# A linear-attention and top-2 expert kernel: when GpSimd issues its indirect writes among the inverses, which slot's product goes first, and ScalarE's order in the first chunk

### Which function is being tuned?

```python
def step(carry, qkv):                      # for each token, in order
    A, M = carry
    q, k, v = qkv
    s_t = sum(k * q)
    u = k / (norm(k) + EPS)
    Au = A @ u
    denom = 1.0 + sum(u * Au)
    A = A - outer(Au, Au) / denom          # A starts as the identity
    M = M + outer(v, s_t * Au / denom)
    return (A, M), M @ q

xn = layernorm(x)
attn = scan(step, xn @ Wq.T + bq, xn @ Wk.T + bk, xn @ Wv.T + bv) @ Wo.T + bo
gate = softmax(xn @ Wg + bg)               # top 2 of 8, made to sum to 1
ffn = sum over the two experts e of gate_e * (xn @ We[e].T + be[e])
out = x + attn + ffn
```

### What does the change do?

Four things change. Among products that could begin at the same time, `turns_of` now takes those of even slots first, and only then those with the most work left. GpSimd sends 20 tiles (instead of 8) before the first second-round staging, then one tile (instead of two) after each staged high part, none after a low part; what is left, with the tails and the dense gates, comes in one piece right behind the last X product of the first round. ScalarE copies the first chunk's transposes before it takes the square root and normalises the second chunk. `xn_ready` is now counted in halves of a chunk, and TensorE's transposes wait for the half they read.

```diff
@@ turns_of
-        could = [(begin(s), -left[s], s) for s, plan in enumerate(plans) if at[s] < len(plan) and begin(s) is not None]
-        time, _, s = min(could)
+        could = [(begin(s), s % 2, -left[s], s) for s, plan in enumerate(plans) if at[s] < len(plan) and begin(s) is not None]
+        time, _, _, s = min(could)
@@ GpSimd, send
-                pool.wait_ge(xn_ready, k + 1)
+                pool.wait_ge(xn_ready, 2 * (k + 1))
@@ GpSimd, inverses
-            send_more(0, 8)
-            sent = 8
+            sent = 20
+            send_more(0, sent)
+            round_one = max(i for i, (s, n, step, it) in enumerate(turns) if n == 0 and step == "X" and it == nit_of(s, 0) - 1)
             for i, (s, n, step, it) in enumerate(turns):
                 staged = 0
...
                         stage_low(q, HALVES)
                         staged += 1
-                if staged and sent < 2 * QT_TILES:
-                    send_more(sent, sent + 2)
-                    sent += 2
-                    if sent == 2 * QT_TILES:
-                        send_tails()
-                        dense_gates()
+                if step == "T" and staged and n == 0 and sent < 2 * QT_TILES:
+                    send_more(sent, sent + 1)
+                    sent += 1
+                if i == round_one:
+                    send_more(sent, 2 * QT_TILES)
+                    sent = 2 * QT_TILES
+                    send_tails()
+                    dense_gates()
@@ ScalarE, normalise
-                ins.then_inc(xn_ready, 1)
+                    if t % 2:
+                        ins.then_inc(xn_ready, 1)
@@ ScalarE, first chunks
-            for g in range(2):
-                sqrt_var(g)
-                normalise(g)
+            sqrt_var(0)
+            normalise(0)
             keep_x(0)
+            sqrt_var(1)
+            normalise(1)
             sqrt_var(2)
@@ TensorE
             def x_transpose(g):
-                pe.wait_ge(xn_ready, g + 1)
                 for h in range(2):
+                    pe.wait_ge(xn_ready, 2 * g + h + 1)
```

### Where does the old version spend its time?

The page is one execution under the profiler, slowest core; times in us unless marked ns, Lnnn a source line. Parts: engine busy times, 40 slices in busy tenths (PEclk is TensorE's granted clock), DMA queues, the critical chain, the costliest instruction groups (busy, mean ns, idle before and its releaser), DMA issues. The chain is left out here.

```text
span 850.5 us, 16613 instructions
## 1 busy us (share of the span) xinstructions
PE 720.0 (85%) x5389; PEld 607.9 (71%) x5389; DVE 496.6 (58%) x1150; ACT 411.1 (48%) x921; POOL 480.0 (56%) x546
## 2 busy tenths in 40 slices
PE   4989889669994079899999899699898996999994
PEld 2667656559973079789887666588786664999994
DVE  5889777895684036496679920233499202556663
ACT  5777686456493026995035454322154454333331
POOL 3006777667888751300238777443077776678775
PEclk9999999899997589999969999799699998999998
DMA  9404543112222700000045666300056664799996
GB/s 294 167 25 143 164 162 131 38 45 101 89 93 77 205 6 1 1 2 2 15 126 174 187 199 198 100 1 0 1 151 176 200 204 137 251 312 301 323 313 211
DMA packets 90750, 113.24 MB, mean 133 GB/s; under 512 B 8908, under 2 KB 79160, under 8 KB 90424
## 3 DMA queue, kind: packets, MB, share of 16 engines
q1 hardware_dynamic: 76856, 74.43, 29.9%
q0 software_dynamic: 13824, 37.91, 12.3%
HBM read 59.71 MB, written 52.59 MB: 132 GB/s over the span
## 5 line engine op out<-in xcount | busy, mean ns | idle before, releaser
L850 POOL DMA_INDIRECT ys<-xs x144 | 152.8, 1061 | 77.6 <-ACT xs L962 43.8
L1773 PE MATMUL pYb<-we_sb,xsT 128*128 x576 | 149.3, 399 | 8.1 <-issue 5.3
L717 POOL DMA_INDIRECT rows<-ring,place x128 | 126.4, 987 | 43.2 <-issue 41.7
L1773 PEld LDWEIGHTS pYb<-we_sb,xsT 128*128 128x128 f32 x576 | 101.5, 194 | 39.1 <-issue 28.4
L1407 DVE SCALAR_TENSOR_TENSOR Vr<-bank,twoI 128x512 f16<-128x512 f32 x123 | 75.6, 682 | 55.6 <-PE bank L1695 40.9
L962 ACT ACTIVATE xs<-pYb,xs 128x256 f32<-128x256 f32 x144 | 60.5, 472 | 92.8 <-PE pYb L1773 91.1
L1597 PE MATMUL qb<-wq,qx 128*128 128x392 f32 x256 | 89.2, 498 | 3.7 <-DVE qkv L1209 3.7
L1693 PE MATMUL bank<-Xr,Sr 128*128 128x128 f16 x492 | 52.6, 229 | 43.6 <-POOL Sl L735 38.6
L1597 PEld LDWEIGHTS qb<-wq,qx 128*128 128x128 f32 x256 | 47.4, 192 | 37.2 <-issue 5.6
L1693 PEld LDWEIGHTS bank<-Xr,Sr 128*128 128x128 f16 x492 | 35.7, 103 | 50.6 <-issue 39.0
L962 ACT ACTIVATE Xr<-bank 128x512 f16<-128x512 f32 x100 | 57.4, 600 | 23.9 <-PE bank L1706 21.4
(11 more groups left out here) (245 smaller groups left out, 1673.0 us busy)
## 6 DMA issues: line engine op xcount, KB each, us to landing
xs<-rows SPq DMA_DIRECT2D x144, 129.0 KB
yin<-ys SPq DMA_DIRECT2D x32, 512.0 KB, 5.7
ring<-in_x SPq DMA_DIRECT2D x16, 512.0 KB, 8.8
xin<-in_x SPq DMA_DIRECT2D x16, 512.0 KB, 6.5
out<-obuf SPq DMA_DIRECT2D x16, 512.0 KB, 3.4
v_dram<-qkv SPq DMA_DIRECT2D x16, 256.0 KB, 2.6
vin<-v_dram SPq DMA_DIRECT2D x16, 256.0 KB, 6.3
ys<-xs POOLq DMA_INDIRECT x144, 3.1
```

Of the source, the lines that this page charges most:

```text
L717: gp.indirect_dma_start(rows[r], bass.IndirectOffsetOnAxis(ap=place[:, q, r, t:t + 1], axis=0), ring[q % 3][:, t, columns(r)], None).then_ ...
L850: gp.indirect_dma_start(ys[r], bass.IndirectOffsetOnAxis(ap=xs[slot][:, t, id_of(r)].bitcast(I32), axis=0), xs[slot][:, t, x_of(r)], None) ...
L1773: ins = mm(pYs[n % 2][:, t], xsT[n % 2][:, t, c], we_sb[:, c, bass.ds(at, D)], start=(c == 0), stop=(c == DC - 1))
```

### How fast was the old version?

| | |
|---|---|
| median of 3 runs | 855.49 us (854.9 to 858.69) |
| the profiled execution's own time | 852.28 us |
| its span | 850.5 us |
| busy: PE / PEld / DVE / ACT / POOL | 720.0 / 607.9 / 496.6 / 411.1 / 480.0 us |
| mean granted TensorE clock | 0.934 of full speed |

### Did it help?

The edit cost 1.0% of the run time.

The changed kernel took 865.17 us (median of 4 runs, 862.35 to 866.71) against 855.19 us before: a ratio of 1.0104, 95% interval [1.0064, 1.0144], so about 1% slower. The profiled execution took 862.35 us with a span of 860.6 us.

What follows compares the result with a forecast made beforehand. The prediction took GpSimd's end of its writes and memsets, near 311 us, as the bound. It summed 23 - 5 + 0.5 = 18.5 us of gain, to 837 us, range 825 to 849.

Steps and rivals of the forecast that it cites:

- GpSimd's end: In the inverses: GpSimd, its work unchanged, still finishes all writes and its two memsets near 311 us.
- The 38.6 us that TensorE waited for Sl: TensorE's idle time before two second-round low parts Sl: claimed to go, as these are staged before remaining writes, tails, gates.
- the third round could begin up to 23 us earlier: Third round of the inverses: first low part, before at 335.7 us, follows GpSimd's end near 311; at most some 23 gained.
- The odd slots' products left over at GpSimd's end: In the inverses: odd slots' products still behind a waiting even slot at 311 us give back about 5 us of gain.
- The late Sr: First second-round Sr moves from 201.2 to about 233 us; even slots want theirs near 220; about 12 us lost there.
- The strongest way to the other side: Even slots meet late Sr and late third round, odd work behind: 12 and 30 us idle, low clock, 860 us; slower 0.05.
- The first chunk: Its copies to qx move before the second normalisation; L1597's products still follow the second chunk's transposes: about 0.5 us gained.

### Why was the prediction wrong?

A gain to 837 us was forecast, with a 5% chance of slower; the kernel became 1% slower, 865.17 us against 855.19 us.

**The main cause is the even-slots-first priority.** Alone, on the kernel before, it gave a ratio of 1.0091 [1.0066, 1.0116], as much loss as the whole change (1.0104). The whole change without it took 829.89 us, ratio 0.97: the rest of the change, GpSimd's new order above all, is worth 3%, and the priority throws that and 1% more away.

**How it loses.** In the list that `turns_of` draws up, the priority moves the packing of slot 0's half blocks for the third round to turn 183, while the odd slots' second round starts at turn 198; without it all packing stands at turns 250 to 265, as the second round ends. (The turns follow from `turns_of` and the kernel's text.) Packing needs GpSimd to have sent all writes and tails and cleared the ring, which it had done at 313.3 us here and between 308.7 and 318.5 us in the other kernels measured. ScalarE reaches the packing at 291 us and waits 18.4 and then 3.1 us there; TensorE waits 20.0 us behind it; and the odd slots' whole second round, which could have run meanwhile, comes after. With the packing and the third round put behind the second round of all slots, still even slots first, and 8 tiles instead of 20 sent ahead, the kernel took 830.27 us, ratio 0.9723. The same GpSimd order without the priority took 828.92 us, ratio 0.9689, so there the priority costs next to nothing by itself; it costs by where it puts the work that waits for GpSimd. Holding the third round back did not suffice where 20 tiles were sent ahead: ratio 0.9971, against 0.97 without the priority. In that kernel the even slots still ask for their Sr before it is staged (25.6 us of waits against 13.0), and the trace has a longer stretch at a low clock (last section); how the difference divides between these was not measured.

**GpSimd's end: right.** The prediction put it near 311 us, because GpSimd's work stays the same; the ring was clear at 313.3 us.

**The 38.6 us that TensorE waited for Sl: right.** They are gone. That the third round could begin up to 23 us earlier was right too, but in the changed kernel only for the two slots packed first: theirs came at 314.3 and 322.3 us, the other six from 373.2 us. Without the priority the first low part came at 312.4 us instead of 335.7, the last at 332.0, and the kernel took 829.89 us.

**The odd slots' products left over at GpSimd's end, put at 5 us: the step that failed.** The prediction took 23 us of gain from the earlier third round and gave back 5 for odd slots' products still standing behind a waiting even slot. From the cleared ring to VectorE's second copy behind the inverses took 132.9 us with the priority and 96.2 us without it, 36.7 us more. With 36.7 in place of 5, the prediction's own sum for the inverses, 23 - 5 = 18 us gained, becomes 13.7 us lost. The traces show the inverses ending 15.3 us later; the rest goes with the ring, clear 1.9 us later than in the kernel without the priority. The mechanism had been named, and taken for a remainder where it was a whole round. Counting in the list how many turns stand behind the first packing (the odd slots' second round, from turn 198) would have shown it.

**The late Sr, put at 12 us: too small, and it did not matter here.** The prediction named it and left it out of its sum, as GpSimd's end was the bound. The first Sr came at 233.0 us as forecast (233), but TensorE asked first for slot 2's, which is staged third, and from 215.8 us on; it waited 23.9 us there. Sending 8 tiles instead of 20 ahead cut all waits for Sr from 25.6 to 7.4 us, and the longest wait at the packing grew from 20.0 to 32.4 us: 863.39 us, ratio 1.009, no gain that the intervals show. Only with the third round held back did the number of tiles ahead count: ratio 0.9971 [0.9931, 1.0011] with 20, 0.9723 [0.9679, 0.9767] with 8.

**The strongest way to the other side was close.** As its main rival the prediction named even slots that reach both the late Sr and the late third round with most odd work queued behind them: 12 and 30 us of idle time in place of 38.6, and 860 us. The run shows 25.6 and 24.2 us, and 865 us. Its 5% was far too little: the list's order, which decides it, can be worked out from the kernel's text.

**The first chunk: a size of no effect.** ScalarE's new order there was put at 0.5 us. The projections began 1.04 us earlier (15.65 against 16.69 us), but by GpSimd's first copies for the inverses near 159 us only 0.12 us were left (159.31 against 159.43). It was not run alone.

### What carries over to other kernels?

When several in-order engines follow one list, a priority for some of the work also brings forward its waits for outside events, and everything behind them in the list stands still. Before changing the priority, mark in the list each turn that needs a late event (here the buffer cleared at 313 us) and see that all work that doesn't need it stands ahead. And a wait that ends before such an event costs only what the event doesn't absorb: here taking 18 us off TensorE's waits for Sr changed nothing that the intervals show until the packing stood later in the list.

### What did the runs show of the hardware?

Near the end of the inverses the granted TensorE clock fell to 0.50 (1.2 GHz) in all eight traced kernels, though TensorE was busy for 3.2 us or more of each stretch of 4 us just before. By the same stretches, and so as an estimate, it fell 6 to 9 us before VectorE's second copy behind the inverses in seven of them, and 33 us before it in the kernel with 20 tiles ahead and the third round held back. Windows of that kernel (window, length, busy us of PE, PEld, DVE, ACT and POOL with counts, then PEclk, DMA share, GB/s):

```profile
390.00:400.00 10.00, 10.00 (x75) 8.58 (x74) 8.04 (x15) 0.00 (x0) 0.00 (x0) 1.00 0.01 2
400.00:410.00 10.00, 9.18 (x88) 7.81 (x86) 3.92 (x7) 3.80 (x8) 0.00 (x0) 0.70 0.01 2
410.00:420.00 10.00, 10.00 (x33) 7.12 (x32) 4.46 (x8) 0.00 (x0) 0.00 (x0) 0.50 0.00 0
420.00:430.00 10.00, 9.35 (x58) 6.97 (x58) 3.34 (x6) 0.00 (x0) 2.33 (x8) 0.50 0.04 9
```

The kernel with 8 tiles ahead, in the same stretch of its work some 16 us earlier:

```profile
374.00:384.00 10.00, 10.00 (x71) 8.49 (x70) 8.07 (x14) 0.00 (x0) 0.00 (x0) 1.00 0.01 2
384.00:394.00 10.00, 9.18 (x109) 8.08 (x107) 6.22 (x11) 3.80 (x8) 0.00 (x0) 1.00 0.01 2
394.00:404.00 10.00, 9.35 (x82) 7.98 (x82) 5.77 (x11) 0.00 (x0) 2.96 (x8) 0.98 0.06 13
404.00:414.00 10.00, 8.45 (x97) 7.92 (x95) 4.17 (x8) 1.19 (x2) 2.17 (x5) 0.50 0.43 118
```

Both clocks fell near 404 us, but the first kernel was some 16 us behind in its work, so more of its products ran at 0.50: from about 404 to 445 us, against about 404 to 417 us. The same products of the third round at the two clocks, first in the kernel with 20 tiles ahead and then in that with 8:

```profile
401.58 4.72 PE L1739 MATMUL bank<-GR,X 64*64 64x64 f32 x61 [0.70 <-ACT X L966]
...
406.37 5.96 PE L1750 MATMUL bank<-GR,Vn 64*64 64x192 f32 x18
```

```profile
385.94 3.77 PE L1739 MATMUL bank<-GR,X 64*64 64x64 f32 x61 [0.70 <-ACT X L966]
...
389.71 10.40 PE L1750 MATMUL bank<-GR,Vn 64*64 64x192 f32 x63
```

At 0.50 one product of L1750 took 0.33 us (5.96 / 18), at 1.00 0.17 us (10.40 / 63). From the third round's first low part to VectorE's second copy the two kernels took 103.7 us (333.35 to 437.05) and 93.0 us (317.37 to 410.39). A difference like this would fit the 9 us between the two groups of runs of the first kernel (four of 844.5 to 846.2 us, six of 853.7 to 857.1 us); only one of its runs has a trace, so that is not shown. What sets the fall off stays open.
